# Local attention of a two-layer kernel: mask added in PSUM, head masks in the projection weights, and another order of work on TensorE and ScalarE

### What does this kernel compute?

```python
x = x + _L0_xattn_ref(_layernorm(x), ctx_4096, ...)   # the change acts here
x = x + _L0_ffn_ref(_layernorm(x), ...)
x = x + _L1_xattn_ref(_layernorm(x), ctx_4096, ...)
x = x + _L1_ffn_ref(_layernorm(x), ...)

# in _L0_xattn_ref: C = 64 channels, T = 512, HEADS = 8, WINDOW W = 16
q, k, v = Wq x + bq, Wk cond + bk, Wv cond + bv
k, v = pad(k, 8 left, 7 right), pad(v, 8 left, 7 right)
dots = einsum('bhdt,bhdtw->bhtw', q, k_win) * hd ** -0.5
attn = softmax(dots)
out = Wo einsum('bhtw,bhdtw->bhdt', attn, v_win) + bo
```

### What was edited?

The band mask now enters the scores on TensorE: an identity times the mask starts each of two PSUM banks, the scores accumulate onto it, and GpSimd's addition is gone. VectorE takes the maximum right behind its transpose of the scores. The choice among four heads moves into four copies of the output weights, each with the rows of one head masked, so that four accumulating matmuls replace one, and a single copy on ScalarE takes the products out of PSUM in place of VectorE's four operations. The bias additions of q, k and v and the high half of the next stage's normed rows move from VectorE to ScalarE. In a step TensorE goes through scores, value transposes and projections in this order, and ScalarE begins with the exponential.

```diff
+    j, t = p % KEYS, np.arange(BLK)
+    inside = (j[:, None] >= t[None]) & (j[:, None] < t[None] + WIN)
     c[:, C_BAND:C_IOTA] = np.where(inside, 0.0, -1e30)
     e = np.arange(EXPERTS)
...
+        oh = sb("wa_oh", [P, 2, HH, UNIT_T])
+        wo = sb("wa_wo", [P, HH, P])
         blank = sb("wa_blank", [P, E])
+        exact_id, exact_band = sb("wa_exact_id", [P, P], F32R), sb("wa_exact_band", [P, BLK], F32R)
...
                     q = u % 4
 
...
+                    if live(n, UNITS):
+                        for b2 in range(2):
+                            nc.tensor.matmul(SC[:, b2, :], exact_id[:], exact_band[:].unsqueeze(1).broadcast_to([P, 256 // BLK, BLK]),
+                                             start=True, stop=False)
+                        for g in range(2):
+                            for i in range(4):
+                                for b2 in range(2):
+                                    rows = slice(b2 * SEQ, (b2 + 1) * SEQ)
+                                    blk = 8 * q + 2 * i + g
+                                    last = nc.tensor.matmul(
+                                        SC[i * KEYS:(i + 1) * KEYS, b2, g * P:(g + 1) * P],
+                                        kp[rows, u // 4, blk * BLK:blk * BLK + KEYS],
+                                        qx[rows, u // 4, blk, :, :].rearrange("p h t -> p (h t)"),
+                                        start=False, stop=g == 1)
+
+                        last.then_inc(S["sc_mm"], 1)
+
+                    m, w = n - 3, (u - 3) % 8
+                    if live(m, UNITS):
+                        slot, qm = w // 4, w % 4
+                        pe.wait_ge(S["v_ready"], t + 1 if q >= 3 else t)
+                        if not isinstance(n, int) or m >= 1:
+                            pe.wait_ge(S["vt_copied"], m)
+                        if not isinstance(n, int) or m >= 3:
+                            pe.wait_ge(S["x_added"], m - 2)
+                        for g in range(2):
+                            t0 = qm * UNIT_T + g * BLK
+                            last = nc.tensor.transpose(VT[:, g * P:(g + 1) * P], vp[:, slot, t0:t0 + P], ident)
+                        last.then_inc(S["vt_mm"], 1)
...
-                    if live(n, UNITS):
-                        for g in range(2):
-                            for i in range(4):
-                                for b2 in range(2):
-                                    rows = slice(b2 * SEQ, (b2 + 1) * SEQ)
-                                    blk = 8 * q + 2 * i + g
-                                    last = nc.tensor.matmul(
-                                        SC[i * KEYS:(i + 1) * KEYS, b2, g * P:(g + 1) * P],
-                                        kp[rows, u // 4, blk * BLK:blk * BLK + KEYS],
-                                        qx[rows, u // 4, blk, :, :].rearrange("p h t -> p (h t)"),
-                                        start=True, stop=True)
-                        last.then_inc(S["sc_mm"], 1)
...
-                        nc.tensor.matmul(AO, wT[:, 3, :], oh[:, (u - 5) % 2, :], start=True, stop=True).then_inc(S["ao_mm"], 1)
+                        else:
+                            pe.wait_ge(S["wo_ready"], 1)
+                        for h in range(HH):
+                            last = nc.tensor.matmul(AO, wo[:, h, :], oh[:, (u - 5) % 2, h, :], start=h == 0, stop=h == HH - 1)
+                        last.then_inc(S["ao_mm"], 1)
...
+                vec.wait_ge(S["w_ready"], 1)
+                for h in range(HH):
+                    last = nc.vector.tensor_scalar(wo[:, h, :], wT[:, 3, :], hh4[:, h:h + 1], None, ALU.mult)
+                last.then_inc(S["wo_ready"], 1)
...
-                def add_bias(t, which, mm, dst, ready):
-                    vec.wait_ge(S[mm], t + 1)
-                    nc.vector.tensor_scalar(dst, PJ, bias[:, which:which + 1], None, ALU.add).then_inc(S[ready], 1)
...
-                    m, w = n - 1, (u - 1) % 4
+                    if q == 3 and live(t + 2, TT) and (not isinstance(t, int) or t >= -1):
+                        normalise(t + 2, slot)
+
+                    if q == 2 and live(t - 2, TT - 1):
+                        norm.normalise(vec, t - 2, slot)
                     if q == 1 and live(t - 2, TT - 1):
                         vec.wait_ge(S["x_added"], 4 * t - 4)
-                    if live(m, UNITS):
-                        vec.wait_ge(S["banded"], m + 1)
-                        nc.vector.reduce_max(mx[:, w, :], sm[:, w, :, :], AX_X).then_inc(S["maxed"], 1)
...
-                            add_bias(t + 1, 0, "q_mm", qp[:], "q_biased")
-                        if q == 1:
-                            add_bias(t + 1, 1, "k_mm", kp[:, 1 - slot, PAD:PAD + E], "k_ready")
...
-                            add_bias(t + 1, 2, "v_mm", vp[:, 1 - slot, PAD:PAD + E], "v_ready")
...
-                    if q == 3 and live(t - 2, TT - 1):
-                        norm.high_by_vector(vec, t - 2, PJ)
-                        norm.low(vec, t - 2, PJ)
...
+                        if q == 1 and live(t - 2, TT - 1):
+                            norm.count(vec, t - 2, slot)
+                            norm.await_count(vec, t - 2)
...
                         nc.vector.transpose(sm[:, u % 4, :, :].rearrange("p (b x) k -> p b (x k)", b=2),
                                             SC).then_inc(S["keyed"], 1)
+                        vec.wait_ge(S["keyed"], n + 1)
+                        nc.vector.reduce_max(mx[:, u % 4, :], sm[:, u % 4, :, :], AX_X).then_inc(S["maxed"], 1)
...
-                    m = n - 4
...
-                        own = oh[:, u % 2, :].rearrange("p (i x) -> p i x", i=4)
-                        for h in range(HH):
-                            part = OH[:, :, h * 2 * BLK:(h + 1) * 2 * BLK]
-                            if h == 0:
-                                nc.vector.tensor_scalar(own, part, hh4[:, h:h + 1], None, ALU.mult).then_inc(S["selected"], 1)
-                            else:
-                                vec.wait_ge(S["selected"], (HH - 1) * m + h)
-                                nc.vector.scalar_tensor_tensor(own, part, hh4[:, h:h + 1], own, ALU.mult,
-                                                               ALU.add).then_inc(S["selected" if h < HH - 1 else "oh_copied"], 1)
+                    if q == 3 and live(t - 2, TT - 1):
+                        norm.low(vec, t - 2, PJ)
...
+                nc.gpsimd.tensor_copy(exact_id[:], ident).then_inc(S["masks_ready"], 1)
+                nc.gpsimd.tensor_copy(exact_band[:], band).then_inc(S["masks_ready"], 1)
...
-                    if live(n, UNITS):
-                        gp.wait_ge(S["keyed"], n + 1)
-                        s = sm[:, u % 4, :, :]
-                        nc.gpsimd.tensor_tensor(s, s, band.unsqueeze(1).broadcast_to([P, 16, KEYS]),
-                                                ALU.add).then_inc(S["banded"], 1)
...
                     nc.scalar.activation(std[:, some], veps[:, some], ACT.Sqrt).then_inc(S["std"], 1)
 
+                def add_bias(t, which, mm, dst, ready):
+                    act.wait_ge(S[mm], t + 1)
...
                         deviations(2, range(FIRST, TT))
 
+                    m, w = n - 1, (u - 1) % 4
+                    if live(m, UNITS):
+                        act.wait_ge(S["subbed"], m + 1)
...
```

More of the change, by code:

```diff
@@ L62 @@
 (C_ID, C_HM, C_HH, C_BAND, C_IOTA, C_BASE, C_STEP, C_LE, C_TILE, C_TURN, C_TRI, C_ONE, C_END) = np.cumsum(
-    [0, P, WH, WH // 2, KEYS, EXPERTS, EXPERTS, EXPERTS, EXPERTS * EXPERTS, SLOT_TILES, SLOT_TILES + 1, P, P]).tolist()
+    [0, P, WH, WH // 2, BLK, EXPERTS, EXPERTS, EXPERTS, EXPERTS * EXPERTS, SLOT_TILES, SLOT_TILES + 1, P, P]).tolist()
 def shape_constants():
@@ L72, in shape_constants @@
     c[:, C_HH:C_BAND] = (p[:, None] % (SEQ // 2)) // WD == np.arange(WH // 2)
-    j, t = np.arange(KEYS), p % BLK
-    inside = (j[None] >= t[:, None]) & (j[None] < t[:, None] + WIN)
+    j, t = p % KEYS, np.arange(BLK)
+    inside = (j[:, None] >= t[None]) & (j[:, None] < t[None] + WIN)
     c[:, C_BAND:C_IOTA] = np.where(inside, 0.0, -1e30)
@@ L227, in high @@
         act.wait_ge(self.transposed, t + 3)
-        self.nc.scalar.activation(self.sh.NTh[:, :, t * P:(t + 1) * P], bank.rearrange("p (c n) -> p c n", c=EC),
+        self.nc.scalar.activation(self.sh.NTh[:, :, bass.ds(t * P, P)], bank.rearrange("p (c n) -> p c n", c=EC),
                                   ACT.Copy).then_inc(self.high_done, 1)
[L231 to L234, removed]
     def low(self, vec, t, bank):
@@ L308, in window_attention @@
         vt = sb("wa_vt", [P, 2, 2, P])
-        oh = sb("wa_oh", [P, 2, UNIT_T])
+        oh = sb("wa_oh", [P, 2, HH, UNIT_T])
+        wo = sb("wa_wo", [P, HH, P])
         blank = sb("wa_blank", [P, E])
+        exact_id, exact_band = sb("wa_exact_id", [P, P], F32R), sb("wa_exact_band", [P, BLK], F32R)
         SC = sh.PS[:, 0:2, 0:256]
@@ L320, in window_attention @@
```

(99 more changed lines are left out.)

### What does the profiler show before the change?

How to read it: one execution, slowest core, us unless ns; L and a number is a source line. 1 busy time by engine, 2 the same in 40 slices (tenths; PEclk the granted TensorE clock), 3 DMA queues, 4 the chain that set the end, 5 groups by cost and what they waited for, 6 DMA issues and landing times. The chain is left out here.

```text
span 1188.1 us, 23615 instructions
## 1 busy us (share of the span) xinstructions
PE 1052.8 (89%) x8818; PEld 844.7 (71%) x8818; DVE 713.9 (60%) x1535; ACT 360.3 (30%) x831; POOL 527.5 (44%) x569
## 2 busy tenths in 40 slices
PE   6677876799999987999999999999999999844894
PEld 3344444588888767888888888888888888533683
DVE  4789999644444467656665565556566566750424
ACT  3444463222222243222222222222222222513231
POOL 0655656134222335554455455444544542136545
PEclk8767665599999988999999999999999999886997
DMA  8980000222111002110101101110111100037668
GB/s 313 394 275 3 0 2 2 55 58 85 35 45 47 27 27 72 28 52 29 45 28 47 35 27 53 28 46 28 36 45 28 36 10 1 1 128 232 194 205 257
DMA packets 61601, 90.88 MB, mean 76 GB/s; under 512 B 10376, under 2 KB 23944, under 8 KB 61512
## 3 DMA queue, kind: packets, MB, share of 16 engines
q1 hardware_dynamic: 51912, 68.09, 18.2%
q10 hardware_dynamic: 6624, 12.06, 3.0%
q0 software_dynamic: 2976, 9.44, 2.5%
HBM read 54.45 MB, written 35.13 MB: 75 GB/s over the span
## 5 line engine op out<-in xcount | busy, mean ns | idle before, releaser
L115 PE MATMUL PS<-NTh,W 128*128 128x256 f32 (+2 forms) x688 | 216.7, 315 | 0.0
L116 PE MATMUL PS<-NTl,W 128*128 128x256 f32 (+2 forms) x688 | 213.9, 311 | 0.0
L117 PE MATMUL PS<-NTh,W 128*128 128x256 f32 (+2 forms) x688 | 213.9, 311 | 0.0
L116 PEld LDWEIGHTS PS<-NTl,W 128*128 128x128 f32 (+1 forms) x688 | 131.2, 191 | 7.0
L117 PEld LDWEIGHTS PS<-NTh,W 128*128 128x128 f32 (+1 forms) x688 | 129.2, 188 | 8.6
L115 PEld LDWEIGHTS PS<-NTh,W 128*128 128x128 f32 (+1 forms) x688 | 129.5, 188 | 7.1
L1433 POOL TENSOR_TENSOR W<-ca_raw,W 128x512 fp32r<-128x512 f32 x64 | 82.5, 1290 | 114.7 <-ACT W L1283 114.7
L1371 DVE TENSOR_REDUCE ca_su<-room 128x4 f32<-128x256 f32 x64 | 26.9, 420 | 155.4 <-ACT room L1299 155.4
L1400 DVE TENSOR_TENSOR room<-PS,ca_sinT 64x512 f32<-64x512 f32 (+1 forms) x192 | 115.1, 600 | 2.6
L115 PE MATMUL PS<-W,ca_aTh 128*128 128x512 f32 x256 | 108.0, 422 | 3.2 <-DVE X L1388 3.1
L117 PE MATMUL PS<-W,ca_aTl 128*128 128x512 f32 x256 | 102.4, 400 | 0.0
(11 more groups left out here) (239 smaller groups left out, 2394.6 us busy)
## 6 DMA issues: line engine op xcount, KB each, us to landing
slots<-wa_blank SPq DMA_DIRECT2D x8, 2048.0 KB, 19.5
ca_raw<-in_L_Wq SPq DMA_DIRECT2D x32, 256.0 KB, 2.7
ca_raw<-in_L_Wo SPq DMA_DIRECT2D x32, 256.0 KB, 2.6
rf_raw<-in_experts SPq DMA_DIRECT2D x28, 256.0 KB, 4.1
outs<-wa_blank SPq DMA_DIRECT2D x1, 5888.0 KB, 31.1
room<-slots ACTq DMA_DIRECT2D x23, 256.0 KB, 3.9
outs<-room ACTq DMA_DIRECT2D x23, 256.0 KB
room<-in_L_Wg SPq DMA_DIRECT2D x10, 256.0 KB, 2.8
```

The source lines that it names most:

```text
L115: nc.tensor.matmul(out, l_hi, r_hi, start=first, stop=False)
L116: nc.tensor.matmul(out, l_hi, r_lo, start=False, stop=False)
L117: return nc.tensor.matmul(out, l_lo, r_hi, start=False, stop=last)
```

### How long did it take before?

| | |
|---|---|
| time, median of 3 runs (lowest to highest) | 1188.69 us (1187.8 to 1189.16) |
| the profiled execution: its own time; its span | 1189.97 us; 1188.1 us |
| TensorE, matmuls: busy | 1052.8 us (89%) |
| VectorE, ScalarE, GpSimd: busy | 713.9 us (60%), 360.3 us (30%), 527.5 us (44%) |
| mean granted clock of TensorE, of full speed | 0.905 |
| score transposes of the 32 units start (VectorE) | from 29.6 to 204.7 us |

### What was predicted before the run?

TensorE and ScalarE together were to bound local attention at about 5.0 us for a unit; some 0.65 us saved for each of 32 units, about 21 us, gave 1168 us, range 1147 to 1191.

### Faster or slower?

Run time went down by 1.7%.

The kernel after takes 1169.36 us (median of 4 runs, 1166.98 to 1171.78), the kernel before beside it 1188.93 us (1187.8 to 1192.01). The ratio is 0.9831 with a 95% interval of 0.9813 to 0.9849: 1.7% or some 20 us faster. The profiled executions, which differ by 23.0 us, took 1189.97 us (span 1188.1) and 1166.98 us (span 1165.1).

The account below looks back on a forecast made before the run.

Parts of the forecast that it names:

- VectorE sets the pace: In the steady part of local attention, VectorE was said to be the limiting engine, busy 119.66 of 125.00 us.
- GpSimd's mask addition: In local attention, GpSimd was to lose one addition of 1268 ns for each unit; no gain was counted for it.
- the sum: Local attention's estimated gain: some 0.65 us for each of 32 units, about 21 us, later stages unchanged.
- VectorE down to 3.3 us for a unit: In local attention's steady part, VectorE was to keep about 73 us after head selection, biases and cast left it.
- TensorE and ScalarE become the bound, at about 5.0 us: In local attention's steady part, these two engines together were to limit each unit after the change, at about 5.0 us.
- TensorE was to need 0.7 to 1.7 us more: Four projections for one and two mask products were to lengthen TensorE's 4.37 us per local-attention unit, by the clock.
- ScalarE, put at 4.0 us for a unit: In local attention, ScalarE with added copies was to need 88 us, nearer 4.7 us per unit with table loads and waits.
- TensorE's order: In local attention, scores first was to let VectorE's transpose and maximum start without waiting for value transposes; no size given.
- The biases and the cast moved to ScalarE: In local attention's 125 us window, bias additions (about 12 us) and the cast (about 4 us) were to leave VectorE.
- The clock: In local attention, a denser TensorE was held likelier to get the higher clock more often; the gain may pass 35 us.
- The feared other side: TensorE's clock sinks to the lower half, its unit grows to some 6.3 us, kernel about 1208 us; slower 0.17 overall.
- The stages behind: The stages after local attention were to stay as they are, with no gain or loss.

### Why was the prediction right?

The forecast was 1168 us (1147 to 1191), faster with a chance of 0.79; measured were 1169.36 us. Size and direction held; the account of what frees the time left out one part, and the busy times that it gave for single engines were off.

**The main cause.** Before, VectorE was busy for 119.66 of 125 us, and its work and a round trip through GpSimd filled the same time: between its transpose of the scores and the maximum lay a mask addition of 1.27 us on GpSimd, and VectorE made the head selection (four operations, about 1.4 us) meanwhile. In order of time, in the kernel before, transpose to maximum:

```profile
155.43 0.67 DVE L562 STREAM_TRANSPOSE wa_sm<-PS 128x512 f32<-128x512 f32 x1
156.03 0.31 DVE L570 SCALAR_TENSOR_TENSOR X<-PS,wa_bias,X 128x128 f32 x1
156.18 1.26 POOL L625 TENSOR_TENSOR wa_sm<-wa_sm,const 128x512 f32<-128x512 f32 x1
156.26 0.33 DVE L582 TENSOR_SCALAR wa_oh<-PS,const 128x128 f32<-128x128 f32 x1
...
156.63 1.12 DVE L585 SCALAR_TENSOR_TENSOR wa_oh<-PS,const,wa_oh 128x128 f32<-128x128 f32 x3
...
157.67 0.68 DVE L516 TENSOR_REDUCE wa_mx<-wa_sm 128x16 f32<-128x512 f32 x1
```

The gain came when both were gone. With the selection alone moved to TensorE and ScalarE, the kernel took 1188.75 us (ratio 0.9984), and VectorE waited 23.3 us of 115 for the mask additions. With the selection moved and the mask put into PSUM, the maximum right behind its transpose, and everything else as before, it took 1172.13 us (0.9844); the whole change has 0.9831 with overlapping intervals. A unit fell from 5.65 to 5.01 us by these two parts and takes 5.05 in the whole change. The whole change with the selection alone put back on VectorE took 1181.11 us (0.9932), so the selection is needed for the rest of the gain. What the mask in PSUM brings without any other part was not timed.

**VectorE sets the pace: half of the story.** That it was the full engine was right. The Trainium skill says in Perfetto Trace Analysis, Identifying the Most-Contended Engine, that the engine with the highest occupancy is the one to optimize first. That holds of what to look at here, with 96% before; but work taken off it brought 2 us until the wait that this work had hidden went too.

**GpSimd's mask addition: the step that was missed.** The prediction named its 1268 ns as work that GpSimd loses, and gave it no place in the sum. VectorE hardly waited for it before, 0.9 us in the first 330 us:

```profile
L516 DVE TENSOR_REDUCE wa_mx<-wa_sm 128x16 f32<-128x512 f32 x32 | 21.7, 677 | 1.1 <-POOL wa_sm L625 0.9 <-issue 0.2
```

But it lies between two operations of VectorE, and with the selection alone moved the freed time turned into the 23.3 us of waiting. Put back into the whole change, with VectorE's maximum one step later and TensorE's work kept, it takes the time to 1195.21 us; that is no price of the addition alone, since the late maximum there closes another chain, through ScalarE and TensorE back to VectorE's addition to x.

**VectorE down to 3.3 us for a unit: too low.** It is 86.14 us in 115, and 115 us hold 22.8 units of 5.05 us, so 3.8 us. The sum took durations of groups off a busy time. But neighbours on an engine overlap at their ends (at 204.15 us a transpose of 0.65 us begins, at 204.72 the next operation), so the durations of VectorE's groups before add up to some 133 us where it was busy for 119.66. Less the 45 us that leave, some 89 us or 4.0 us for a unit stay. With waits between them they overlap less after: there the groups add up to some 92 us where VectorE is busy for 86.14.

**TensorE and ScalarE become the bound, at about 5.0 us.** The size is right, the account is not, and the agreement is in part luck: they are busy for 83% and 75%. TensorE was to need 0.7 to 1.7 us more than its 4.37 us for a unit; it is busy for 95.21 us in 22.8 units, 4.2 us. The added products cost what was estimated: the output products are busy for 37.2 us in place of 21.8, and the mask products for 18.7 us, together 1.07 us for each of 32 units. But at the higher granted clock the groups that stay became shorter, as the scores did (0 to 330 us, the kernel before and the kernel after):

```profile
L432 PE MATMUL PS<-wa_qx,wa_kp 64*32 64x128 f32 x1024 | 31.3, 373 | 0.9 <-issue 0.9
...
L398 PE MATMUL PS<-wa_qx,wa_kp 64*32 64x128 f32 x1024 | 25.0, 308 | 0.6 <-issue 0.6
```

ScalarE, put at 4.0 us for a unit and at 4.7 with table loads and waits, is busy for 86.09 us, 3.8 us for a unit, with its table loads in it. What fills the rest of 5.05 us is waits of one engine for the other, told below. TensorE's order, said to let VectorE start earlier, is worth little in the steady part: with TensorE's order of before put back into the whole change a unit took 5.09 us in place of 5.05, and the kernel 1175.91 us (0.9865 against 0.9831). The biases and the cast moved to ScalarE show no gain of their own, since without them, and without the new orders, the two parts above reach the same time for a unit.

**The clock.** That a denser TensorE would get the higher clock more often was right: 0.65 before, 0.93 after. That this might bring more than 35 us was not. When the kernel before made its output product four times over, the granted clock rose to 0.87 and the kernel took 1199.87 us, 9 us longer; with the selection alone moved it was 0.91 and the kernel 2 us faster. A higher clock is therefore not enough. Whether the gain needs it is open: with the selection moved and the mask in PSUM it was 0.97, and no run has both parts at the lower clock. The feared other side, a clock at its lower level with TensorE the bound, didn't come.

**The stages behind.** They were to stay as they are. From the last addition of local attention to the first activation of the feed-forward it took 9.7 us before, at a granted clock of 0.57, and 7.4 us after, at 1.00: 2.3 us that the sum didn't have.

### What holds the kernel now

The longest waits of TensorE's and VectorE's own, from 75 to 190 us, in the kernel after (us in total, times, longest):

```profile
DVE X L557 <- PE PS L460: 19.9, 17, 2.6
...
PE PS L460 <- ACT wa_vt L632: 14.5, 12, 2.5
```

and one of each in order of time:

```profile
145.23 0.58 ACT L665 ACTIVATE wa_oh<-PS 128x512 f32<-128x512 f32 x1
...
145.83 1.28 ACT L626 ACT_TABLE_LOAD   x1
...
147.12 0.63 ACT L626 ACTIVATE wa_sm<-wa_sm 128x512 f32<-128x512 f32 x1
...
147.66 0.36 ACT L632 ACTIVATE wa_vt<-PS 128x256 f32<-128x256 f32 x1
...
148.27 1.13 PE L460 MATMUL PS<-wa_oh,wa_wo 128*128 128x128 f32 x8 [2.44 <-ACT wa_vt L632]
...
149.55 0.35 DVE L557 SCALAR_TENSOR_TENSOR X<-PS,wa_bias,X 128x128 f32 x1 [2.29 <-PE PS L460]
```

Once for each tile, after the square root of the next stage's norm, ScalarE loads the exponential's table; the copy of the values stands behind it, TensorE's output products wait 2.44 us for that copy, and VectorE 2.29 us for the products. That these waits set the 5.05 us is read from the trace and not shown by a run. With the two parts alone, and ScalarE's order of before, TensorE's longest wait is another (16.0 us of 115 for VectorE's addition to x), and a unit takes 5.01 us. Whether the copy ahead of the exponential would be better in the whole change wasn't tried.

### What carries over to other kernels?

When a full engine is to be relieved, look at what lies between its own operations on other engines: what the work to be moved now hides becomes a wait once it is gone. Here the work alone brought 2 us and the pair 18, so plan for the pair. And an experiment that does one part alone can show next to no gain although that part is needed for all of it.

### What did the hardware show that was not expected?

A clock that rises isn't a gain by itself: 0.87 in place of 0.65 went with 9 us more when the output product was made four times over, and 0.91 with 2 us less when the head selection alone was moved.

The switch of ScalarE's function table takes 1283 ns in each of the loads, and the exponential starts at 147.12 us, about 0.01 us after the load that began at 145.83 has ended; the operation ahead of the load had ended at 145.81. The Trainium skill, in ScalarE: Activation LUTs, What ACT_TABLE_LOAD costs, has the same 1283 ns for the load, which the trace bears out, and puts about 2.66 us to a whole switch; here it is about 1.31 us from the end of one operation to the start of the next, and the measurement decides.
